# Two graph layers with residual layer norms on one core: the last super-block's rows two tiles at a time, ELU from one exponential, widths 272 and 784

## The chip, the cores and the metric

The kernel runs on 1 core of one Trainium2 chip. The metric is the device time of one execution in microseconds (us). The kernel before has a median of 2823.17 us over 3 runs (2817.13 to 2824.98).

A core has a matrix engine (TensorE, PE in the profile; its weight loads are PEld), a vector engine (VectorE, DVE), an activation engine (ScalarE, ACT), GpSimd (POOL) and SyncE (SP), which here only issues DMAs. The engines run side by side and are ordered by semaphores alone. SBUF is the on-chip memory of 128 partitions, PSUM holds the eight banks that matmuls write.

## The reference

```python
def _layernorm(x, axis=-1, eps=1e-05):
    m = jnp.mean(x, axis=axis, keepdims=True)
    v = jnp.var(x, axis=axis, keepdims=True)
    return (x - m) / jnp.sqrt(v + eps)

def _L0_gnn_ref(user_feat, item_feat, adj, W_item, b_item, W_user, b_user):
    h = item_feat @ W_item.T + b_item
    b = user_feat @ W_user.T + b_user
    return jax.nn.relu(adj @ h + b)

def _L1_gnn_ref(h, adj, W, a):
    Wh = h @ W
    Wh1 = Wh @ a[:OUT_DIM, :]
    Wh2 = Wh @ a[OUT_DIM:, :]
    e = jax.nn.leaky_relu(Wh1 + Wh2.T, negative_slope=ALPHA)
    attention = jax.nn.softmax(jnp.where(adj > 0, e, NEG_INF), axis=1)
    h_prime = attention @ Wh
    return jax.nn.elu(h_prime)

x = _layernorm(x + _L0_gnn_ref(x, item_feat, adj, ...))
x = _layernorm(x + _L1_gnn_ref(x, adj, W, a))
```

x is 10000 x 128, adj is 10000 x 10000, all in float32. ELU is max(v, 0) + exp(min(v, 0)) - 1.

## The kernel before

**Layer 1** goes over the rows of adj in 19 blocks of 512 and one of the last 272 rows, which is handled at a width of TW = 288 (a multiple of 32). For each block adj is loaded, transposed in 32 x 32 squares by DVE (line 575, one instruction for each half of a chunk of 8 steps), and contracted over 79 steps of 128 columns by PE (line 497). ACT takes the sign of the transposed chunk (line 876), DVE packs the signs to bits (lines 643, 649, 658), and a bit mask goes to DRAM. The normalised rows x1 of a block, and two scores for each row (t and s), are worked out in the middle of the next block's chunks (ACT line 894, DVE 579 to 630, PE 470 and 478) and stored to DRAM too.

**Between the layers** SP loads x1 again in another layout (line 357), then the t scores (line 351) and the s scores of the first super-block (line 372). DVE and ACT make from them the factors of the second layer (DVE lines 718 to 733, ACT 966 to 979).

**Layer 2** goes over the rows in 10 super-blocks of 1024 columns; the last, number 9, has KW = 512 + 288 = 800. In each step (79 of them) DVE makes 128 x width attention weights from the unpacked mask (line 820) and PE contracts them in two matmuls, the first of 512 columns (line 537), the second of the rest (line 538). Eight slots of weights lie between the two engines. A float32 matmul stands in the trace as two passes.

**The rows of a super-block** are finished in the middle of the next one: ACT copies both accumulators to SBUF (lines 1009, 1010), PE multiplies each tile of 128 rows with w_fin (line 525), which gives 128 columns of h' and one of the softmax's denominator. ACT copies the denominators (line 1016), DVE guards and inverts them (lines 759 to 764), makes their negative (766) and adds the mean row where a denominator is zero (773). ACT forms relu(-v) and relu(v) with scales -1/den and 1/den (lines 1025, 1029) and exp(-relu(-v)) in one instruction (1031). DVE puts ELU together (780), adds x1 (784), and takes statistics (788, 793); ACT takes the square root (1035), DVE the reciprocal and the scaled mean (799, 801); ACT writes the normalised rows (1041) and issues the store. The helpers are `quotient`, `row_stats2` and `scales2` on DVE, `out_products` on PE and `layer2` on ACT. For super-blocks 0 to 8 all this is called in chunks 2, 4 and 5 of the next super-block's loop. For super-block 9 nothing follows: the same helpers run once more after the last contraction, each over all of its 7 tiles.

The order on each engine is the order of the code; nothing is scheduled by a planner.

## Time and profile before

| | |
|---|---|
| median of 3 runs | 2823.17 us (2817.13 to 2824.98) |
| profiled execution | 2819.2 us, of which 2817.5 us from the first to the last instruction |
| mean granted TensorE clock | 0.992 of full speed |
| PE busy | 2760.2 us, 98% |
| DVE busy | 2428.4 us, 86% |
| ACT busy | 909.4 us, 32% |
| HBM read and written | 443.85 MB and 23.55 MB |

The profile is of one execution, which was 4 us shorter than the median. PE is busy in nearly every one of the page's 40 slices; the exceptions are the first one, the change from layer 1 to layer 2 near 1430 to 1447 us, and the end. A busy share is an average: the end of the program, where the engines work one after the other, is a stretch of 24 us in which the share of each is low and every wait counts. Times given from here on are those of the trace, counted from the first instruction.

### The profile page before, as it was taken

Reading aid. Unit: us, or ns where it says so; the run is one execution under the profiler, and the core shown is the slowest. Engines: PE = TensorE matmul, PEld = TensorE weight load, DVE = VectorE, ACT = ScalarE, POOL = GpSimd, SP = SyncE. Lnnn points to the kernel's source line nnn. Section 1 sums busy time; section 2 is a strip of 40 time slices with the busy share of each in tenths; the row PEclk is TensorE's granted clock in tenths of the full one; section 3 lists DMA queues with packets and bytes.
Section 4 is the critical chain, followed back from the end, with each engine's and each line's share of the span. In section 5 each row is a group of like instructions: output and inputs, shape, how many; then the busy total and the mean of one; then the engine's idle time right before and its main releaser. Section 6 shows DMA issues by size and latency. Waiting matters only on the chain. (4 is left out here: it accounts for less than half of the span.)

```text
span 2817.5 us, 22898 instructions
## 1 busy us (share of the span) xinstructions
PE 2760.2 (98%) x7034; PEld 1287.6 (46%) x7034; DVE 2428.4 (86%) x2622; ACT 909.4 (32%) x745; POOL 3.5 (0%) x33
## 2 busy tenths in 40 slices
PE   7999999999999999999989999999999999999996
PEld 5444444444444444444544444444444444444453
DVE  3888888888888888888888898989898989898995
ACT  2555555555555555555540010111111111111112
POOL 0000000000000000000000000000000000000000
PEclk9999999999999999999989999999999999999998
DMA  9999999999999999999880000000010101010000
GB/s 240 322 309 321 301 317 311 313 312 311 316 310 312 314 316 310 312 313 322 247 225 0 19 15 19 15 19 27 7 34 0 34 0 34 0 34 0 15 8 13
DMA packets 309573, 468.18 MB, mean 166 GB/s; under 512 B 17160, under 2 KB 144136, under 8 KB 309384
## 3 DMA queue, kind: packets, MB, share of 16 engines
q1 hardware_dynamic: 170776, 239.06, 29.7%
q10 hardware_dynamic: 138736, 228.41, 26.7%
q8 instruction: 26, 0.43, 0.1%
q14 instruction: 35, 0.29, 0.0%
HBM read 443.85 MB, written 23.55 MB: 166 GB/s over the span
## 5 line engine op out<-in xcount | busy, mean ns | idle before, releaser
L497 PE MATMUL bank<-adj_t,area_h 128*128 128x512 f32 (+1 forms) x3160 | 1340.6, 583 | 2.3 <-DVE adj_t L575 2.3
L575 DVE STREAM_TRANSPOSE adj_t<-area_r 128x2048 f32<-128x2048 f32 (+3 forms) x400 | 893.3, 2233 | 200.3 <-PE bank L497 100.6
L820 DVE SCALAR_TENSOR_TENSOR adj_t<-area_r,c_col,area_h 128x1024 f32<-128x1024 uint8 (+2 forms) x790 | 955.3, 1257 | 103.3 <-PE bank L538 102.0
L497 PEld LDWEIGHTS bank<-adj_t,area_h 128*128 128x128 f32 x3160 | 596.2, 190 | 709.9 <-issue 698.6
L876 ACT ACTIVATE mask_out<-adj_t 128x4096 uint8<-128x4096 f32 (+1 forms) x200 | 699.9, 3501 | 642.4 <-DVE packing L643 370.8
L537 PE MATMUL bank<-adj_t,area_r 128*128 128x512 f32 x1580 | 808.7, 593 | 8.8 <-DVE adj_t L820 8.8
L538 PE MATMUL bank<-adj_t,area_r 128*128 128x512 f32 (+1 forms) x1580 | 778.3, 574 | 0.0
L538 PEld LDWEIGHTS bank<-adj_t,area_r 128*128 128x128 f32 x1580 | 300.8, 190 | 379.0 <-issue 379.0
L537 PEld LDWEIGHTS bank<-adj_t,area_r 128*128 128x128 f32 x1580 | 299.8, 190 | 353.0 <-issue 319.8
L752 DVE TENSOR_TENSOR area_h<-area_p,bit_of 128x2048 uint32<-128x2048 uint32 (+1 forms) x100 | 221.2, 2212 | 0.0
L1009 ACT COPY area_h<-bank 128x512 f32<-128x512 f32 x10 | 5.9, 586 | 470.4 <-PE bank L538 470.4
L643 DVE SCALAR_TENSOR_TENSOR packing<-mask_out 128x512 uint32<-128x512 uint32 (+1 forms) x200 | 133.9, 670 | 2.7 <-ACT mask_out L876 2.7
L1025 ACT ACTIVATE area_h<-area_h,den 128x128 f32<-128x128 f32 (+1 forms) x79 | 24.2, 388 | 174.3 <-DVE area_h L773 174.3
L649 DVE SCALAR_TENSOR_TENSOR packing<-packing 128x256 uint32<-128x256 uint32 (+1 forms) x200 | 75.4, 377 | 0.0
L1041 ACT ACTIVATE area_s<-area_h,mean_r,rstd_o 128x128 f32<-128x128 f32 (+1 forms) x79 | 31.5, 481 | 96.3 <-DVE mean_r L801 96.3
L1035 ACT ACT_TABLE_LOAD x10 | 12.8, 1283 | 142.0 <-DVE mv L793 141.9
L658 DVE SCALAR_TENSOR_TENSOR packed<-packing 128x128 uint32<-128x128 uint32 (+1 forms) x200 | 49.4, 247 | 0.0
L1016 ACT COPY den<-bank 128x3 f32<-128x3 f32 (+2 forms) x30 | 2.9, 170 | 114.4 <-PE bank L525 114.4
L669 DVE TENSOR_TENSOR area_h<-bank,b_item_row 128x512 f32<-128x512 f32 (+1 forms) x20 | 12.6, 674 | 26.1 <-PE bank L446 26.1
L972 ACT ACT_TABLE_LOAD x8 | 10.3, 1283 | 58.2 <-DVE area_r L728 56.1
L623 DVE TENSOR_SCALAR area_s<-bank,mv,rstd_o 128x128 f32<-128x128 f32 (+1 forms) x79 | 27.0, 404 | 0.3
L470 PEld LDWEIGHTS bank<-z_right,area_s 128*128 128x128 f32 (+1 forms) x158 | 20.6, 190 | 10.4 <-issue 8.6
(106 smaller groups left out, 487.3 us busy)
## 6 DMA issues: line engine op xcount, KB each, us to landing
area_r<-in_adj_dram SPq DMA_DIRECT2D x312, 512.0 KB, 10.6
area_r<-in_adj_dram ACTq DMA_DIRECT2D x312, 512.0 KB, 11.0
area_r<-in_adj_dram SPq DMA_DIRECT2D x78, 480.0 KB, 8.7
area_r<-in_adj_dram ACTq DMA_DIRECT2D x78, 480.0 KB, 8.9
mask_scratch<-packed ACTq DMA_DIRECT2D x40, 320.0 KB, 9.3
area_p<-mask_scratch SPq DMA_DIRECT2D x20, 640.0 KB, 6.1
x_scratch<-area_s ACTq DMA_DIRECT2D x20, 256.0 KB, 8.3
area_h<-x_scratch SPq DMA_DIRECT2D x10, 512.0 KB, 4.0
```

The lines of the kernel that those rows point to most:

```text
L497: mm = nc.tensor.matmul(acc1[par][:, 0:width], h[:, c * SPC + s, :], adj_t[:, c % 2, s * width:(s + 1) * width], start=(c == 0 and s == 0) ...
L537: nc.tensor.matmul(acc2[par][0][:, 0:IB], awh[:, b, :], prob[:, slot, 0:IB], start=b == 0, stop=b == STEPS - 1)
L538: nc.tensor.matmul(acc2[par][1][:, 0:width - IB], awh[:, b, :], prob[:, slot, IB:width], start=b == 0, stop=b == STEPS - 1).then_inc(step_ ...
L575: nc.vector.transpose(dst, src).then_inc(half_turned, 1)
L623: last = nc.vector.tensor_scalar(x1_rows[0:m, t, :], bank[0:m, at:at + D], mv[0:m, t, 0:1], rstd_o[0:m, t:t + 1], ALU.subtract, ALU.mult)
L643: nc.vector.scalar_tensor_tensor(out=packs[:, 0:4, 0:w], in0=m[:, 0:4, :], scalar=4, in1=m[:, 4:8, :], op0=ALU.logical_shift_left, op1=ALU ...
L649: nc.vector.scalar_tensor_tensor(out=packs[:, 4:6, 0:w], in0=packs[:, 0:2, 0:w], scalar=2, in1=packs[:, 2:4, 0:w], op0=ALU.logical_shift_l ...
L658: nc.vector.scalar_tensor_tensor(out=packed[:, c // HC, at:at + w], in0=packs[:, 4, 0:w], scalar=1, in1=packs[:, 5, 0:w], op0=ALU.logical_ ...
L752: nc.vector.tensor_tensor(unpacked[:, c % 2, 0:n, 0:w], packed_in[:, par, c, None, 0:w].to_broadcast([P, n, w]), bit_of[:, 0:n, None].to_b ...
L820: nc.vector.scalar_tensor_tensor(out=prob[:, n, 0:width], in0=lhs, scalar=c_col[:, b:b + 1], in1=unpacked[:, c % 2, n, 0:width // 4].bitca ...
L876: nc.scalar.activation(mask_out[:, c % 2, 0:w], adj_t[:, c % 2, 0:w], ACT.Sign).then_inc(mask_made, 1)
L1041: last = nc.scalar.activation(o_out[0:m, t, :], quot[0:m, t * D:(t + 1) * D], ACT.Identity, bias=mean_r[0:m, t:t + 1], scale=rstd_o[0:m, t ...
```

## The change

1. KW is 512 + 272 = 784. The second matmul of each step of super-block 9 has 272 columns for 288, the weights that DVE makes 784 for 800, and a mask chunk's unpacking 8 x 196 words for 8 x 200. In layer 1's last block PE contracts 272 columns; DVE's transposes, ACT's signs and the packing stay at 288. Relu, residual and the third tile of z, its statistics and normalised rows (16 partitions for 32) follow.
2. In all super-blocks ELU is made as min(exp(v), 1) + relu(v) - 1. ACT runs Relu and Exp, 8 tiles each, with scale 1/den; relu(-v), the exponential over 1024 columns and the negative of 1/den (DVE line 766) are gone. DVE's `min, add` takes the place of `add, add`, and the addition of x1 becomes a scalar_tensor_tensor with -1.
3. Super-block 9's rows are finished in pairs of tiles, (0,1), (2,3), (4,5) and (6): PE starts on tiles 0 to 3 after the first of ACT's two copies and writes each pair to a PSUM bank of its own; DVE reads the denominators from PSUM, with no copy on ACT; ACT alternates Relu and Exp; DVE's ELU, residual and statistics go pair by pair, after the quotients of all pairs. Two activations on one column (lines 1120 and 1128) bring the exp and the sqrt tables in early. The last rows are written by DVE (tiles 0 to 3) and ACT (tiles 4 to 6), and stored by three DMAs, one of them from SP.

```diff
-    KW = IB + TW
+    KW = IB + TAIL
...
+            sp.wait_ge(pair_rows_dve, 1)
+            lo = (NK - 1) * SB
+            sp.dma_start(out[lo:lo + 4 * P, :].rearrange("(t p) d -> p t d", p=P), o_out[:, 0:4, :]).then_inc(rows_stored, 16)
...
-                        mm = nc.tensor.matmul(acc1[par][:, 0:width], h[:, c * SPC + s, :],
-                                              adj_t[:, c % 2, s * width:(s + 1) * width],
+                        mm = nc.tensor.matmul(acc1[par][:, 0:live], h[:, c * SPC + s, :],
+                                              adj_t[:, c % 2, s * width:s * width + live],
...
-            out_products(NK - 1, KW)
+            pe.wait_ge(quotients, NK - 1)
+            for g, tiles in last_pairs():
+                pe.wait_ge(sums_sb, 2 * NK - 1 if g < 2 else 2 * NK)
+                for t, m in tiles:
+                    mm = nc.tensor.matmul(ps_last[g][0:m, (t % 2) * OD:(t % 2 + 1) * OD], sums[:, t * P:t * P + m], w_fin[:, :],
+                                          start=True, stop=True)
+                mm.then_inc(pair_product, 1)
...
-                nc.vector.tensor_scalar(den[:, 4, 0:nt], den[:, 3, 0:nt], -1.0, None, ALU.mult).then_inc(den_steps, 1)
...
-                nc.vector.scalar_tensor_tensor(out=relu_p[:, 0:w], in0=exp_n[:, 0:w], scalar=-1.0, in1=relu_p[:, 0:w],
-                                               op0=ALU.add, op1=ALU.add).then_inc(elu_done, 1)
+                nc.vector.scalar_tensor_tensor(out=relu_p[:, 0:w], in0=exp_n[:, 0:w], scalar=1.0, in1=relu_p[:, 0:w],
+                                               op0=ALU.min, op1=ALU.add).then_inc(elu_done, 1)
...
-                nc.vector.tensor_tensor(quot[:, 0:w], relu_p[:, 0:w], x1_in[:, 0:w], ALU.add).then_inc(residual2_added, 1)
+                nc.vector.scalar_tensor_tensor(out=quot[:, 0:w], in0=relu_p[:, 0:w], scalar=-1.0, in1=x1_in[:, 0:w],
+                                               op0=ALU.add, op1=ALU.add).then_inc(residual2_added, 1)
...
+            def last_quotient(g, tiles):
+                dve.wait_ge(pair_product, g + 1)
+                lo, n = 2 * g, len(tiles)
+                d_in = ps_last[g][:, 0:n * OD].rearrange("p (t d) -> p t d", d=OD)[:, :, D:OD]
+                nc.vector.tensor_scalar(den[:, 1, lo:lo + n, None], d_in, 0.0, None, ALU.is_equal)
+                nc.vector.tensor_scalar(den[:, 2, lo:lo + n, None], d_in, LEAST, None, ALU.max).then_inc(pair_den, 1)
+                dve.wait_ge(pair_den, 3 * g + 1)
+                nc.vector.tensor_tensor(den[:, 2, lo:lo + n], den[:, 1, lo:lo + n], den[:, 2, lo:lo + n], ALU.max).then_inc(pair_den, 1)
+                dve.wait_ge(pair_den, 3 * g + 2)
+                nc.vector.reciprocal(den[:, 3, lo:lo + n], den[:, 2, lo:lo + n]).then_inc(pair_den, 1)
+                for t, m in tiles:
+                    at = (t % 2) * OD
+                    last = nc.vector.scalar_tensor_tensor(out=quot[0:m, t * D:(t + 1) * D], in0=wh_mean[0:m, :], scalar=den[0:m, 1, t:t + 1],
+                                                          in1=ps_last[g][0:m, at:at + D], op0=ALU.mult, op1=ALU.add)
+                last.then_inc(pair_quotient, 1)
+
+            def last_stats(g, tiles):
+                mine = slice(2 * g * D, (2 * g + len(tiles)) * D)
+                dve.wait_ge(pair_exp, g + 1)
+                nc.vector.scalar_tensor_tensor(out=relu_p[:, mine], in0=exp_n[:, mine], scalar=1.0, in1=relu_p[:, mine],
+                                               op0=ALU.min, op1=ALU.add).then_inc(pair_elu, 1)
...
-                    last = nc.scalar.activation(exp_n[0:m, mine], quot[0:m, mine], ACT.Relu, scale=den[0:m, 4, t:t + 1])
-                last.then_inc(relu_halves, 1)
+                    nc.scalar.activation(relu_p[0:m, mine], quot[0:m, mine], ACT.Relu, scale=den[0:m, 3, t:t + 1])
                 for t, m in tiles_of(width):
                     mine = slice(t * D, (t + 1) * D)
-                    nc.scalar.activation(relu_p[0:m, mine], quot[0:m, mine], ACT.Relu, scale=den[0:m, 3, t:t + 1])
-                act.wait_ge(relu_halves, k + 1)
-                nc.scalar.activation(exp_n[:, 0:w], exp_n[:, 0:w], ACT.Exp, scale=-1.0).then_inc(exp_done, 1)
+                    last = nc.scalar.activation(exp_n[0:m, mine], quot[0:m, mine], ACT.Exp, scale=den[0:m, 3, t:t + 1])
+                last.then_inc(exp_done, 1)
...
+            nc.scalar.activation(table_warm[:, 1:2], eps_col[:, :], ACT.Exp)
+            for g, tiles in last_pairs():
+                act.wait_ge(pair_quotient, g + 1)
+                for t, m in tiles:
+                    mine = slice(t * D, (t + 1) * D)
+                    nc.scalar.activation(relu_p[0:m, mine], quot[0:m, mine], ACT.Relu, scale=den[0:m, 3, t:t + 1])
+                    last = nc.scalar.activation(exp_n[0:m, mine], quot[0:m, mine], ACT.Exp, scale=den[0:m, 3, t:t + 1])
+                last.then_inc(pair_exp, 1)
+            nc.scalar.activation(table_warm[:, 2:3], eps_col[:, :], ACT.Sqrt)
```

ACT at the end of the program, before the change. The names in these rows: area_h holds the sums, quotients, relu(v), exp and x1, area_s the finished rows, den the denominators.

```order
L1009 COPY area_h<-bank 128x512
L1010 COPY area_h<-bank 128x288
L1016 COPY den<-bank 128x3 x2
L1016 COPY den<-bank 128x1
L1025 ACTIVATE area_h<-area_h,den 128x128 x6
L1025 ACTIVATE area_h<-area_h,den 32x128
L1029 ACTIVATE area_h<-area_h,den 128x128 x6
L1029 ACTIVATE area_h<-area_h,den 32x128
L1031 ACT_TABLE_LOAD
L1031 ACTIVATE area_h<-area_h 128x896
L1035 ACT_TABLE_LOAD
L1035 ACTIVATE std_o<-mv,eps_col 128x7
```

The same stretch after the change; lines 1125 and 1126 (Relu and Exp) alternate for seven tiles.

```order
L1077 COPY area_h<-bank 128x512
L1078 COPY area_h<-bank 128x272
L1120 ACT_TABLE_LOAD
L1120 ACTIVATE table_warm<-eps_col 128x1
L1125 ACTIVATE area_h<-area_h,den 128x128
L1126 ACTIVATE area_h<-area_h,den 128x128
...
L1125 ACTIVATE area_h<-area_h,den 16x128
L1126 ACTIVATE area_h<-area_h,den 16x128
L1128 ACT_TABLE_LOAD
L1128 ACTIVATE table_warm<-eps_col 128x1
L1132 ACTIVATE std_o<-mv,eps_col 128x7
L1137 ACTIVATE area_s<-area_h,mean_r,rstd_o 128x128 x2
```

The three copies of denominators and the wide exponential are gone, the exp table's load stands right behind the copies of the sums, and there are two table loads as before.

DVE at the end of the program, before the change.

```order
L764 RECIPROCAL den<-den 128x7
L766 TENSOR_SCALAR den<-den 128x7
L773 SCALAR_TENSOR_TENSOR area_h<-wh_mean,den,bank 128x128 x6
L773 SCALAR_TENSOR_TENSOR area_h<-wh_mean,den,bank 32x128
L780 SCALAR_TENSOR_TENSOR area_h<-area_h 128x896
L784 TENSOR_TENSOR area_h<-area_h 128x896
L788 BN_STATS stats<-area_h 128x6 x6
```

The same work after the change: the last pair's quotient, the first pair's statistics and the last pair's, and the end.

```order
L870 TENSOR_SCALAR den<-bank 128x1
L871 TENSOR_SCALAR den<-bank 128x1
L873 TENSOR_TENSOR den<-den 128x1
L875 RECIPROCAL den<-den 128x1
L878 SCALAR_TENSOR_TENSOR area_h<-wh_mean,den,bank 16x128
L885 SCALAR_TENSOR_TENSOR area_h<-area_h 128x256
L888 SCALAR_TENSOR_TENSOR area_h<-area_h 128x256
L893 BN_STATS stats<-area_h 128x6 x2
...
L888 SCALAR_TENSOR_TENSOR area_h<-area_h 128x128
L893 BN_STATS stats<-area_h 16x6
L905 BN_AGGR mv<-stats 128x2 x6
L912 TENSOR_SCALAR area_s<-area_h,rstd_o,mean_r 128x128 x4
```

One chain of five small operations for all tiles became four chains of four, two wide operations became eight of 256 and 128 columns, and four tiles of the final rows moved to DVE.

## Rows read from the trace of the kernel before

**Rows 1.** Windows: stretch, PE busy, PEld, DVE, ACT, POOL, clock, DMA share, GB/s

```profile
1862.00:1998.00 136.00, 136.00 (x330) 61.24 (x329) 124.91 (x123) 13.62 (x33) 0.00 (x0) 1.00 0.07 18
2794.00:2818.00 24.00, 1.94 (x14) 1.55 (x14) 7.12 (x30) 11.64 (x30) 0.00 (x0) 0.64 0.06 17
```

**Rows 2.** Timeline, start of super-block 9: start, us, engine, line, operation, idle before

```profile
2685.74 0.58 ACT L1009 COPY area_h<-bank 128x512 f32<-128x512 f32 x1 [47.43 <-PE bank L538]
```

**Rows 3.** Timeline, two of super-block 9's matmuls, of 288 and 512 columns

```profile
2791.62 0.65 PE L538 MATMUL bank<-adj_t,area_r 128*128 128x288 f32 x2
2792.11 1.02 PE L537 MATMUL bank<-adj_t,area_r 128*128 128x512 f32 x2
```

**Rows 4.** Waits, super-block 9: total us, times, longest

```profile
DVE adj_t L820 <- PE bank L538: 5.8, 13, 1.9
```

**Rows 5.** Timeline, layer 1's last block and the change of layers

```profile
1408.66 15.74 PE L497 MATMUL bank<-adj_t,area_h 128*128 128x288 f32 x64
1415.89 0.43 DVE L575 STREAM_TRANSPOSE adj_t<-area_r 128x256 f32<-128x256 f32 x1
1425.54 0.24 ACT L919 COPY ts_row<-bank 8x128 f32<-8x128 f32 x1
1431.83 0.50 ACT L894 ACTIVATE area_s<-bank,b_user_col 128x288 f32<-128x288 f32 x1 [2.91 <-PE bank L497]
1439.25 0.24 DVE L718 STREAM_TRANSPOSE t_cols<-t_blocks 128x64 f32<-128x64 f32 x1 [1.99 <-DMA t_blocks<-t_scratch]
1440.49 0.75 DVE L728 TENSOR_SCALAR area_r<-area_r,shift 128x1024 f32<-128x1024 f32 x1 [0.82 <-DMA area_r<-s_scratch]
```

**Rows 6.** Timeline, from the last contraction to the last store

```profile
2793.65 0.59 ACT L1009 COPY area_h<-bank 128x512 f32<-128x512 f32 x1 [43.88 <-PE bank L538]
2794.59 1.94 PE L525 MATMUL bank<-w_fin,area_h 128*128 128x129 f32 x14 [0.98 <-ACT area_h L1010]
2796.57 0.29 ACT L1016 COPY den<-bank 128x3 f32<-128x3 f32 x3 [2.03 <-PE bank L525]
2796.89 0.17 DVE L759 TENSOR_SCALAR den<-den 128x7 f32<-128x7 f32 x1 [12.93 <-ACT den L1016]
2797.37 0.20 DVE L764 RECIPROCAL den<-den 128x7 f32<-128x7 f32 x1
2797.68 1.88 DVE L773 SCALAR_TENSOR_TENSOR area_h<-wh_mean,den,bank 128x128 f32<-128x128 f32 x7
2799.59 2.15 ACT L1025 ACTIVATE area_h<-area_h,den 128x128 f32<-128x128 f32 x7 [2.73 <-DVE area_h L773]
2803.80 1.28 ACT L1031 ACT_TABLE_LOAD   x1
2805.09 0.95 ACT L1031 ACTIVATE area_h<-area_h 128x896 f32<-128x896 f32 x1
2806.07 1.09 DVE L780 SCALAR_TENSOR_TENSOR area_h<-area_h 128x896 f32<-128x896 f32 x1 [6.51 <-ACT area_h L1031]
2807.20 1.09 DVE L784 TENSOR_TENSOR area_h<-area_h 128x896 f32<-128x896 f32 x1
2808.39 1.44 DVE L788 BATCH_NORM_STATS2 stats<-area_h 128x6 f32<-128x128 f32 x7
2809.93 0.56 DVE L793 BATCH_NORM_AGGREGATE mv<-stats 128x2 f32<-128x6 f32 x7
2810.53 0.30 ACT L1035 ACTIVATE std_o<-mv,eps_col 128x7 f32<-128x7 f32 x1 [3.19 <-DVE mv L793]
2811.30 2.80 ACT L1041 ACTIVATE area_s<-area_h,mean_r,rstd_o 128x128 f32<-128x128 f32 x7 [0.47 <-DVE mean_r L801]
2814.54 0.56 ACTq L1052 DMA_DIRECT2D out_dram<-area_s  x1
```

**Rows 7.** Groups by form after 1440 us: busy us, mean ns, idle before

```profile
L773 DVE SCALAR_TENSOR_TENSOR area_h<-wh_mean,den,bank 128x128 f32<-128x128 f32 x78 | 21.0, 341 | 0.0
L623 DVE TENSOR_SCALAR area_s<-bank,mv,rstd_o 128x128 f32<-128x128 f32 x2 | 0.7, 406 | 0.0
```

More of the change, by code:

```diff
@@ L151, in resnorm_two_graph_layers @@
         ps_top = banks[7]
+        ps_last = banks[4:8]
         weights_loaded = sem("weights_loaded")
@@ L258, in tiles_of, with last_pairs @@
             return [(t, min(P, width - t * P)) for t in range(-(-width // P))]
+        def last_pairs():
+            tiles = tiles_of(KW)
+            return [(g, tiles[2 * g:2 * g + 2]) for g in range(-(-len(tiles) // 2))]
         def load_adjacency(eng, k, u, width, quarters):
@@ L480, in contract @@
             def contract(k, par, width, first):
+                live = width if width == IB else TAIL
                 pe.wait_ge(x_loaded, 32 * (k + 1))
@@ L705, in _ @@
             blocks(dve, transposes)
-            residual(NB, TW)
+            residual(NB, TAIL)
             pack2(NB, NC - 2, TW)
             pack3(NB, NC - 2, TW)
-            row_stats1(NB, TW)
-            scores(NB, TW)
+            row_stats1(NB, TAIL)
+            scores(NB, TAIL)
             dve.wait_ge(t_max_taken, NB + 1)
@@ new lines, in last_stats @@
+            def last_stats(g, tiles):
[3 more added lines that the diff above has]
+                                               op0=ALU.min, op1=ALU.add).then_inc(pair_elu, 1)
+                dve.wait_ge(pair_elu, g + 1)
+                nc.vector.scalar_tensor_tensor(out=quot[:, mine], in0=relu_p[:, mine], scalar=-1.0, in1=x1_in[:, mine],
+                                               op0=ALU.add, op1=ALU.add).then_inc(pair_residual, 1)
+                dve.wait_ge(pair_residual, g + 1)
+                nc.vector.nop(nofuse=True)
+                for t, m in tiles:
+                    last = nc.vector.bn_stats(stats[0:m, t, :], quot[0:m, t * D:(t + 1) * D])
+                last.then_inc(pair_stats, 1)
@@ new lines, in _ @@
+            dve.wait_ge(rows_ready, NK - 1)
+            for g, tiles in last_pairs():
+                last_quotient(g, tiles)
+            dve.wait_ge(x1_loaded, 16 * NK)
+            for g, tiles in last_pairs():
+                last_stats(g, tiles)
+            dve.wait_ge(pair_stats, len(last_pairs()))
+            nc.vector.nop(nofuse=True)
+            for t, m in tiles_of(KW):
+                last = nc.vector.bn_aggr(mv[0:m, t, :], stats[0:m, t, :])
+            last.then_inc(norm2_moments, 1)
@@ L848, in _ @@
+            scales2(NK - 1, KW)
+            dve.wait_ge(norm2_steps, 2 * NK)
+            dve.wait_ge(rows_stored, 32 * (NK - 1))
+            nc.vector.nop(nofuse=True)
+            for t, m in tiles_of(KW)[0:4]:
+                last = nc.vector.tensor_scalar(o_out[0:m, t, :], quot[0:m, t * D:(t + 1) * D], rstd_o[0:m, t:t + 1], mean_r[0:m, t:t + 1],
+                                               ALU.mult, ALU.add)
+            last.then_inc(pair_rows_dve, 1)
         @block.scalar
@@ L956, in _ @@
             layer1(NB, 1, TW, False, 0)
-            relu(NB, 1, TW)
-            deviations(NB, TW)
-            nc.scalar.activation(table_warm[:, :], eps_col[:, :], ACT.Exp)
+            relu(NB, 1, TAIL)
+            deviations(NB, TAIL)
+            nc.scalar.activation(table_warm[:, 0:1], eps_col[:, :], ACT.Exp)
             def columns(part):
@@ L1056, in _ @@
             super_blocks(act, layer2)
-            act.wait_ge(rows_stored, 32 * NK)
+            nc.scalar.activation(table_warm[:, 1:2], eps_col[:, :], ACT.Exp)
+            for g, tiles in last_pairs():
+                act.wait_ge(pair_quotient, g + 1)
+                for t, m in tiles:
+                    mine = slice(t * D, (t + 1) * D)
[3 more added lines that the diff above has]
+            nc.scalar.activation(table_warm[:, 2:3], eps_col[:, :], ACT.Sqrt)
+            nt = len(tiles_of(KW))
+            act.wait_ge(norm2_moments, NK)
+            act.wait_ge(norm2_steps, 2 * (NK - 1))
+            nc.scalar.activation(std_o[:, 0:nt], mv[:, 0:nt, 1:2].rearrange("p t o -> p (t o)"), ACT.Sqrt,
+                                 bias=eps_col[:, 0:1]).then_inc(norm2_deviations, 1)
+            act.wait_ge(rows_stored, 32 * (NK - 1))
+            act.wait_ge(norm2_steps, 2 * NK)
+            for t, m in tiles_of(KW)[4:]:
+                last = nc.scalar.activation(o_out[0:m, t, :], quot[0:m, t * D:(t + 1) * D], ACT.Identity, bias=mean_r[0:m, t:t + 1],
+                                            scale=rstd_o[0:m, t:t + 1])
+            last.then_inc(pair_rows, 1)
+            lo, full = (NK - 1) * SB, (N - (NK - 1) * SB) // P
+            act.wait_ge(pair_rows, 1)
+            act.dma_start(out[lo + 4 * P:lo + full * P, :].rearrange("(t p) d -> p t d", p=P), o_out[:, 4:full, :]).then_inc(rows_stored, 16)
+            act.dma_start(out[lo + full * P:N, :], o_out[0:N - lo - full * P, full, :]).then_inc(rows_stored, 16)
+            act.wait_ge(rows_stored, 32 * NK + 16)
 _INS = ['x', 'adj', 'L0_gnn_item_feat', 'L0_gnn_W_item', 'L0_gnn_b_item', 'L0_gnn_W_user', 'L0_gnn_b_user', 'L1_gnn_W', 'L1_gnn_a']
```

46 lines of the change are left out of this document (24 added, 22 removed).

## The prediction

> **What bounds the kernel now.** I read the windows first. In the middle of layer 2 PE is busy for the whole stretch, 136.00 of 136 us, and DVE for 124.91; in the last 24 us PE is busy for 1.94, DVE for 7.12 and ACT for 11.64 [rows 1]. So there are two kinds of stretch: where PE sets the pace only its own columns count, and at the end every instruction of a serial chain counts, whoever runs it.
>
> Then the pace of super-block 9: its sums are ready at 2793.65 [rows 6], those of super-block 8 at 2685.74 [rows 2], which is 107.91 us. From the matmul rows, two passes of 288 columns take 2792.11 - 2791.62 = 0.49 us, and a lone pass's length past the next one's start goes out of 0.65 and 1.02 alike, so two passes of 512 take 0.49 + (1.02 - 0.65) = 0.86 at most [rows 3]. 79 steps of 0.49 + 0.86 = 1.35 are 106.7 us; with the products of super-block 8 between them (16 passes, some 1.95, as the 14 of [rows 6] take 1.94) this is 108.6, the measured time to 0.7, which is what rounding by 0.01 in a step makes of 79. PE never waits there, and DVE waited for PE, 5.8 us in 13 places [rows 4].
>
> Last, the timeline after 2793.65 [rows 6]. Its time zero below is 2793.65; the trace ends at 2817.50, so the tail is 23.85 us: copies and products to 2.92, denominators to 4.03, quotients to 5.94, both relus to 10.15, a table load and exp to 12.42, ELU, residual, statistics to 16.88, square root and scales to 17.65, rows to 20.48, stores to 23.85.
>
> **Middle super-blocks: 0.** ACT does 16 activations of about 0.31 (2.15 / 7, [rows 6]), 4.9 us, for 16 such and an exponential of 1024 columns; it loses one long instruction and sits idle for over 40 us in each super-block ([rows 2], before the copy). DVE loses one small operation (0.17, like line 759 of [rows 6]) in 9 places, and exchanges a tensor_tensor for a scalar_tensor_tensor of the same length, 1.09 and 1.09 [rows 6]. PE is the pace there [rows 1], so neither shows. The cover would be gone if DVE's own work filled 136 us; it fills 124.91.
>
> **Super-block 9's width: -2.1 us.** Each of 158 passes loses 16 columns. The slope from 288 to 512 columns is (0.43 - 0.245) / 224 = 0.83 ns a column, so 16 x 0.83 x 158 = 2.1 us. A lower bound comes from the 129-column pass: 1.94 / 14 = 0.139 [rows 6], a slope of (0.245 - 0.139) / 159 = 0.67 and 1.7 us. I take 2.1, the slope of the neighbours. DVE keeps up: its weights narrow too (16 of 800 columns, 1 ns each by the slope below, 1.3 us over 79), against 5.8 us of slack that shrinks by 2.1.
>
> **Layer 1's width: -0.3 us.** By PE alone it is the same 2.1 us. But from chunk 5 on DVE, which keeps its 288, is as late as PE. PE starts line 497's row at 1408.66 [rows 5]; a chunk of 8 steps takes 8 x 0.49 = 3.9, so it wants chunk 6 at 1416.4; the last transposed square of chunk 6 is there at 1415.89 + 0.43 = 1416.32 [rows 5]. The margin is 0.1 us. A PE faster by 0.2 in each chunk runs into DVE's weights, and gains back only what DVE gains by being released earlier, some 1 us of 2.1. And the end of this contraction (1431.83, line 894) isn't what layer 2 waits for: DVE stood 1.99 us before line 718 for the t scores' DMA and 0.82 before line 728 for the s scores' [rows 5]. Those start from the store behind line 919 (1425.54), which follows chunk 7, and then it is DMAs that decide. I give this 0.3, the shift of DVE's chain up to chunk 7 as far as I can follow it; the bounds are 2.1 (all of it comes through) and -0.5 (the DMAs meet differently; the 0.82 wait is the nearest row to such a shift).
>
> **The tail: -6.6 us.** Step by step, from zero:
> The first copy ends at 0.59 and PE starts at 0.64, not at 0.94. Four passes: 1.94 less ten of the 14 at a pitch of 0.128 is 0.66, and 0.04 to the reader, so the first pair is there at 1.34 (bounds 0.56 for 4 x 0.139, and 1.94).
> DVE's quotient of a pair: line 759 to line 764 took 2797.37 - 2796.89 = 0.48 with both compares, the maximum and the hand-offs. The trace has a two-column read from PSUM nowhere; below it lies the 0.17 of line 759 from SBUF, above it the 0.341 of a 128-column one from PSUM [rows 7]. I take 0.17, since both have a few columns, and keep 0.17 more for each pair as the upper end. The additions need no reciprocal, so they start some 0.12 after it starts, at 0.27 each (1.88 / 7): 0.48 + 0.12 + 0.54 = 1.14 for a pair, 0.87 for the last. DVE is through at 1.34 + 3 x 1.14 + 0.87 = 5.63, where before it was through at 5.94. So much for the early start: four chains eat nearly all of it.
> ACT starts at 2.6. Its exp table (1.28) loads from 0.9 to 2.2, behind the second copy, while it waits for DVE. 14 activations of 0.307 end at 6.9. Before, they ended at 10.15 and the table and exp at 12.42.
> DVE's statistics start at 5.63 and never wait for ACT: pair 1 is exponentiated at 3.9, the last at 6.9. The length of a scalar_tensor_tensor: 1.09 at 896 columns [rows 6] and 0.341 at 128 [rows 7] give 0.975 ns a column and 0.216 for each instruction. 256 columns take 0.466. A pair: 0.466 + 0.04 + 0.466 + 0.10 + 2 x 0.206 (1.44 / 7) = 1.48, with the gaps between lines 780, 784 and 788; the last, of one tile, 0.341 + 0.04 + 0.341 + 0.10 + 0.28 = 1.10. 5.63 + 3 x 1.48 + 1.10 = 11.17.
> Aggregates 0.10 + 0.56: 11.83. Square root 0.02 + 0.30, its table long loaded: 12.15. Reciprocal, scaled mean and hand-offs 0.47 (before line 1041): 12.62.
> Rows: ACT's three at 2.80 / 7 = 0.40, with 0.05 for the last's end: 13.87. DVE's four of some 0.25 (nearest row 0.406 from PSUM, [rows 7]; from SBUF 1024 columns take 0.75, [rows 5]) are done at 13.7, at 14.3 by the upper bound; SP's store then goes out no later than ACT's second.
> Stores: ACT's second was issued at 20.89 and the trace ended 2.96 later. Now it is issued at 13.87 + 0.03 + 0.41 = 14.31, so the tail ends at 17.3. 23.85 - 17.3 = 6.6 (6.55). Bounds: 5.0, if the denominators cost 0.17 more in each of 4 pairs and 9 new hand-offs 0.1 each; 7.5, if hand-offs overlap and quotients take only their 7 x 0.27.
>
> Splitting wide DVE work is what speaks against this change. The rows say 0.216 us for each instruction beside the columns, so the two 896-wide operations (2.18) become eight that sum to 3.48. The Trainium skill (VectorE: DVE Perf Modes, The TRN2 errata — SBUF-src ops pay a fixed extra latency per instruction) says the same more strongly: many small tiles pay the fixed latency each time, and one should tile at 512 elements or more. Its formula for a float32 two-tensor operation, (N + 151) / 0.96 ns, gives an estimate of 0.42 and 0.29 us for 256 and 128 columns, 3.12 for the eight; by it the tail would be 0.4 shorter than I say. No row here has the 256-column form.
>
> **Sum.** 0 + 2.1 + 0.3 + 6.6 = 9.0 us. The profiled execution, 2819.2 us, would take 2810.2. It lies 4 us under the median, so from 2823.17 the forecast is 2814.2. About 0.3% (8.5 us) is what a measurement of this kernel can tell from no change; the forecast lies just past it.
>
> **Rivals.**
> A. The pairs pay less. For it: DVE alone runs from 1.34 to 12.6 without a pause, so each 0.1 on its 30 dependent operations is paid in full, and the denominators' read is new. Against it: all hand-offs were measured in the same chain at 0.02 to 0.10. The tail gives 4.5, the sum is 6.9: 2816.3.
> B. Layer 1's 2.1 comes through whole, if the DMAs in front of lines 718 and 728 move with PE and not with DVE. Against it: the margin of 0.1 at chunk 6. 9.0 + 1.8 = 10.8: 2812.4.
> C. Super-block 9 becomes DVE's: PE's steps shorten, DVE's slack goes, and the 2.1 is not paid out. For it: DVE had only 5.8 us to spare, and its unpacking and the rows of super-block 8 fall into the same stretch. Against it: DVE narrows as well. 6.9: 2816.3.
> D. Slower: ACT alternates Relu and Exp seven times. If the two needed different tables, 13 loads of 1.28 would follow the first: the exponentials end at 6.9 + 16.6 = 23.5, and from there the last pair's statistics to the end take 17.3 - 10.1 = 7.2, so the tail is 30.7, 6.9 longer than before, and with 2.4 gained elsewhere the time is 2827.7, slower by 4.5 us. It decides from ten loads on ((3.2 + 9.0) / 1.28). Against it: line 1025's Relu ran with no load ahead of it, after a square root, and the load stood before line 1031's Exp [rows 6]; and the instruction rows of the change hold two loads in the tail. The Trainium skill (ScalarE: Activation LUTs, What ACT_TABLE_LOAD costs) prices a switch at 2.66 us, a load of 1.283 and a drain of 1.38; by it this rival would be 22.5 us slower, at 2845.7. The trace shows the load of 1.28 and then Exp 0.01 later, without such a drain.
>
> **How the numbers follow.** The forecast 0.61, A 0.15, B 0.12, C 0.07, D 0.04, and 0.01 that nothing changes. Of the forecast's 0.61 two thirds lie past 8.5 us (its own spread is 8.0 to 10.0, and two medians of three runs, with 8 us between the extremes of one, differ by chance by a few us): 0.40. B adds 0.11, A and C some 0.04. Faster by over 0.3%: 0.55. Within 0.3%: 0.41. Slower by over 0.3%: 0.04. The unknown terms together span a gain of 6.2 (5.0 + 1.7 - 0.5) to 11.7 (7.5 + 2.1 + 2.1), which is 2811.5 to 2817.0 from the median; with the runs' own 4 us about it, the range is 2807.5 to 2821.
>
> **What would show it.** The contraction's second matmul pitched 0.013 shorter a pass, and super-block 9 at 105.8 us between its copies. The first matmul of layer 2 only a few tenths earlier, with DMA waits before the transposes of t scores and the cap of the s scores still there, the first of them longer. In the tail: DVE unbroken from about 1.3 to 12.6 us after the first copy, pairs 1.14 and 1.48 us apart, ACT through with its exponentials at 6.9, both table loads behind waits, and 17.3 us to the end. Idle time on DVE there, a load between Relu and Exp, or a PE that waits for weights in super-block 9 would each break a step; a middle super-block in which PE's passes don't follow each other as closely as before would break the zero.

## The result and the profile after

The changed kernel takes 2808.16 us (median of 7 runs, 2806.64 to 2812.81); the kernel before, on the same chip and over 7 runs, 2819.01 (2814.37 to 2824.98). The ratio is 0.9963, interval 0.9954 to 0.9972: faster by 0.37%, some 10.4 us. The forecast was 9.0 us, taken off a median of 2823.17 us over 3 runs, which lies 4.2 above the median over 7.

The windows of a middle super-block and of the end, as [rows 1] (PE, PEld, DVE, ACT, POOL busy, clock, DMA share, GB/s):

```profile
1858.00:1994.00 136.00, 136.00 (x330) 61.33 (x329) 124.78 (x122) 13.31 (x33) 0.00 (x0) 1.00 0.06 18
2788.00:2805.00 17.00, 2.04 (x15) 1.52 (x14) 10.20 (x51) 9.60 (x24) 0.00 (x0) 0.65 0.09 24
```

The middle is as it was. In the tail DVE is busy for 10.2 us of 17, where it was for 7.1 of 24: the tail became DVE's.

The timeline of the copies that open super-block 9's contraction and its rows, with the waits of DVE for PE between them (against [rows 2, 4] and the first of [rows 6]):

```profile
2682.38 0.58 ACT L1077 COPY area_h<-bank 128x512 f32<-128x512 f32 x1 [47.10 <-PE bank L555]
2788.18 0.58 ACT L1077 COPY area_h<-bank 128x512 f32<-128x512 f32 x1 [43.10 <-PE bank L555]
```

```profile
DVE adj_t L842 <- PE bank L555: 5.3, 12, 1.9
```

2788.18 - 2682.38 is 105.80 us for 107.91. DVE still waits for PE, 5.3 us in 12 places. The 5.8 in 13 places of [rows 4] take in one wait that lies ahead of the stretch; cut at the two copies, the kernel before has 5.3 in 12 places as well. DVE is busy for 91.15 of the 105.80 us, where it was for 92.98 of 107.91.

Layer 1's last block and the change of layers, as [rows 5] (timeline: start, us, what, idle before):

```profile
1414.40 7.79 PE L514 MATMUL bank<-adj_t,area_h 128*128 128x272 f32 x32 [0.49 <-DVE adj_t L598]
1423.51 0.24 ACT L987 COPY ts_row<-bank 8x128 f32<-8x128 f32 x1
1429.21 0.49 ACT L962 ACTIVATE area_s<-bank,b_user_col 128x272 f32<-128x272 f32 x1 [2.51 <-PE bank L514]
1434.42 0.23 DVE L741 STREAM_TRANSPOSE t_cols<-t_blocks 128x64 f32<-128x64 f32 x1
1437.63 0.75 DVE L751 TENSOR_SCALAR area_r<-area_r,shift 128x1024 f32<-128x1024 f32 x1 [2.60 <-DMA area_r<-s_scratch]
1443.92 2.05 PE L554 MATMUL bank<-adj_t,area_r 128*128 128x512 f32 x2 [8.97 <-DVE adj_t L842]
```

The first row is PE's new wait for DVE at chunk 6, 0.49 us. Layer 2's start still waits for a DMA, now only that of the s scores (2.60). Before, layer 2's first matmul was this row, 14.94 us behind the relu of [rows 5]:

```profile
1446.77 1.19 PE L537 MATMUL bank<-adj_t,area_r 128*128 128x512 f32 x1 [8.78 <-DVE adj_t L820]
```

The tail, as [rows 6]:

```profile
2788.91 1.90 PE L574 MATMUL bank<-w_fin,area_h 128*128 128x129 f32 x14 [0.77 <-ACT area_h L1077]
2789.07 1.28 ACT L1120 ACT_TABLE_LOAD   x1
2789.70 0.16 DVE L870 TENSOR_SCALAR den<-bank 128x2 f32<-128x2 f32 x1 [11.02 <-PE bank L574]
2790.74 0.15 DVE L870 TENSOR_SCALAR den<-bank 128x2 f32<-128x2 f32 x1
...
2793.33 0.32 DVE L878 SCALAR_TENSOR_TENSOR area_h<-wh_mean,den,bank 16x128 f32<-16x128 f32 x1
2793.58 0.41 DVE L885 SCALAR_TENSOR_TENSOR area_h<-area_h 128x256 f32<-128x256 f32 x1
2794.02 0.42 DVE L888 SCALAR_TENSOR_TENSOR area_h<-area_h 128x256 f32<-128x256 f32 x1
2794.55 0.49 DVE L893 BATCH_NORM_STATS2 stats<-area_h 128x6 f32<-128x128 f32 x2
2794.67 0.38 ACT L1126 ACTIVATE area_h<-area_h,den 16x128 f32<-16x128 f32 x1
2794.95 0.41 DVE L885 SCALAR_TENSOR_TENSOR area_h<-area_h 128x256 f32<-128x256 f32 x1
2795.07 1.28 ACT L1128 ACT_TABLE_LOAD   x1
...
2799.38 0.30 ACT L1132 ACTIVATE std_o<-mv,eps_col 128x7 f32<-128x7 f32 x1 [2.82 <-DVE mv L905]
2800.21 1.26 ACT L1137 ACTIVATE area_s<-area_h,mean_r,rstd_o 128x128 f32<-128x128 f32 x3 [0.53 <-DVE mean_r L823]
2800.26 1.11 DVE L912 TENSOR_SCALAR area_s<-area_h,rstd_o,mean_r 128x128 f32<-128x128 f32 x4
2801.94 0.49 ACTq L1143 DMA_DIRECT2D out_dram<-area_s  x1
```

From 2789.70 to the aggregates DVE shows no idle time; a pair of quotients takes 1.04 us (the two L870 rows), a pair of statistics 1.37 (the two L885 rows). ACT ends its exponentials at 2795.05 and waits 2.82 for the moments. The trace ends at 2804.9.

Cut at the same six events, the two profiles give this (us; the stages are differences of rows like those above):

| stage | before | after |
|---|---|---|
| start of layer 1's last block | 1391.66 | 1390.29 |
| that block, up to its relu | 40.17 | 38.92 |
| relu to layer 2's first matmul | 14.94 | 14.71 |
| super-block 0 | 139.75 | 139.23 |
| each of super-blocks 1 to 8 | 137.40 | 137.40 |
| super-block 9 | 107.91 | 105.80 |
| tail | 23.85 | 16.72 |
| span | 2817.5 | 2804.9 |

The span is given to 0.1 us, and the tail is counted to its end, so a tail is good to 0.05 us and a difference of two to 0.1. The spans differ by 12.6 us. 1.25 + 2.11 + 7.13 = 10.5 of it are the block, super-block 9 and the tail. The rest, 1.4 + 0.2 + 0.5, lies in stages that the experiments show to differ between any two executions. 10.5 is what the ratio says (10.4).

### The profile page after: what moved, and what is told of

It is laid out like the page before. It is cut to its first block, busy times and chain, and to the rows that moved or that the text cites. A ratio compares the mean times of both kernels' runs of the same rounds, so it can differ in the third digit from the quotient of the medians.

```text
span 2804.9 us, 22893 instructions
## 1 busy us (share of the span) xinstructions
PE 2757.1 (98%) x7034; PEld 1291.7 (46%) x7034; DVE 2427.5 (87%) x2634; ACT 898.5 (32%) x730; POOL 3.5 (0%) x33
## 4 chain that ended last, share of the span: by engine, by line
PE 96%; DMA 2%; DVE 1%; issue 0%; ACTq 0%; ACT 0%; SPq 0%; DVEq 0%
PE bank L514 46%; PE bank L554 24%; PE bank L555 23%; DMA area_r<-in_adj_dram 1%; PE bank L512 1%; PE bank L486 1%; PE bank L542 1%; DMA area_p<-in_L_gnn_item_feat_dram 1%; DVE adj_t L598 0%; PE bank L502 0%; PE bank L462 0%; ACTq L292 0%; DMA s_scratch<-ts_row 0%; PE bank L454 0%; DMA b_user_col<-in_L_gnn_b_user_dram 0%
## 5 line engine op out<-in xcount | busy, mean ns | idle before, releaser
L1095 ACT ACTIVATE area_h<-area_h,den 128x128 f32<-128x128 f32 x72 | 22.0, 388 | 168.4 <-DVE area_h L794 168.4
L1109 ACT ACTIVATE area_s<-area_h,mean_r,rstd_o 128x128 f32<-128x128 f32 x72 | 28.7, 481 | 95.6 <-DVE mean_r L823 95.6
L692 DVE TENSOR_TENSOR area_h<-bank,b_item_row 128x512 f32<-128x512 f32 (+1 forms) x20 | 12.6, 674 | 25.9 <-PE bank L462 25.9
L462 PE MATMUL bank<-w_t,area_p 128*128 128x128 f32 x158 | 23.5, 314 | 2.5 <-ACT area_p L934 2.5
```

Source lines behind the costliest of these rows:

```text
L1109: last = nc.scalar.activation(o_out[0:m, t, :], quot[0:m, t * D:(t + 1) * D], ACT.Identity, bias=mean_r[0:m, t:t + 1], scale=rstd_o[0:m, t ...
```

## The experiments

All times are of the stages just named, each from one profiled execution. The kernels groups_of_3, groups_of_1, no_warm and rows_by_act ran once each, so that only their stages are compared, not their whole times. None of these kernels leaves out any of the computation.

### The kernel before, a second time (before_again)

> The kernel before, a second time. It tells how far the stages of two executions of the same instructions differ. Theory (deterministic stages): layer 2's super-blocks 137.40 us, super-block 9 107.91, the tail 23.85 again, each to 0.1; layer 1's last block (from its first matmul to relu) 40.2 to 0.2. Rival (the DMAs between the layers vary by themselves): from relu of the last block to layer 2's first matmul 14.9 us before; if this differs by 1 us or more here, the change's 0.2 there is chance.

No edit. Ratio to before 1.0002 (0.9992 to 1.0012). The block took 40.17, super-block 9 107.91, the tail 23.85: as before to what the rows resolve. Relu to layer 2 took 14.15 for 14.94, super-block 0 139.98 for 139.75, and the last block began at 1394.72 for 1391.66. So the first theory holds for what PE, DVE and ACT pace. The change of layers does vary: its 0.79 is short of the 1 us that the rival named, but over three times the 0.2 by which the change differs there. Differences under 1 us there, or 3 us at the start, mean nothing.

### Layer 1's width alone (layer1_width)

```diff
+                live = width if width == IB else TAIL
...
-                        mm = nc.tensor.matmul(acc1[par][:, 0:width], h[:, c * SPC + s, :],
-                                              adj_t[:, c % 2, s * width:(s + 1) * width],
+                        mm = nc.tensor.matmul(acc1[par][:, 0:live], h[:, c * SPC + s, :],
+                                              adj_t[:, c % 2, s * width:s * width + live],
```

> The kernel before, with 272 for 288 columns in PE's contraction of layer 1's last block alone. Theory 1 (DVE shares the pace from chunk 5 on): PE's block is 1.2 to 1.4 us shorter, not 2.1, with one wait of PE for DVE's transpose of about 0.5 us near chunk 6; layer 2's first matmul comes 0.3 to 1.5 us earlier counted from the block's first matmul. Rival (all of PE's saving comes through): 2.1 us and no wait. The total: 0.3 to 1.5 us faster, ratio 0.9995 to 0.9999, inside the noise; super-blocks and tail as before.

Measured: the block takes 38.92 us, 1.25 shorter and not 2.1, with a wait of 0.49 for DVE at chunk 6; relu to layer 2 14.20; super-block 9 107.91, tail 23.86. Ratio 0.9998 (0.9989 to 1.0007), which can't tell 1.25 us from nothing. Theory 1's block holds. From the block's first matmul, layer 2's first comes 53.12 us later, 1.99 earlier than in the profile of before and 1.20 earlier than in before_again; the theory had 0.3 to 1.5, and one pair of profiles can't decide it. On whether the block's 1.25 reaches layer 2: in the four profiles at a width of 288 (both of before, old_widths and elu_only), the distance from relu is 14.94, 14.15, 15.29 and 15.38; in the six at 272 with SP's order unchanged (after, this one, groups_of_3, groups_of_1, no_warm, rows_by_act) 14.71, 14.20, 14.86, 15.34, 15.79 and 14.11. The means, 14.94 and 14.84, don't differ, while one group varies by 1.7. Counted from the block's first matmul, layer 2's comes at 54.3 to 55.5 us in the four, 55.1 on average, and at 53.0 to 54.7 in the six, 53.8 on average: 1.35 earlier. So nothing of the 1.25 is seen to be given back, though with this spread a few tenths could be.

### Pairs and ELU with the old widths (old_widths)

```diff
-    KW = IB + TAIL
+    KW = IB + TW
...
-                live = width if width == IB else TAIL
+                live = width
```

> The changed kernel with widths 288 and 800 again in both layers: pairs and ELU alone. Theory: super-block 9 is 107.9 us again, the tail is 16.7 us, so it is about 7.1 us faster than before (ratio 0.9975), and slower than the full change by 2.1 + 1.3 = 3.4. Rival (the pairs are worth less and the widths more): super-block 9 differs from 107.9, or the tail from 16.7.

Super-block 9 took 107.91, the block 40.17 and the tail 16.69. Ratio to before 0.9974 (0.9965 to 0.9983), 7.3 us. The theory holds in each stage, and by the two ratios this kernel is 3.1 us slower than the full change, for 3.4. The widths' share of super-block 9 is 2.11, and the tail's gain doesn't depend on them.

### ELU alone (elu_only)

```diff
-                nc.vector.tensor_scalar(den[:, 4, 0:nt], den[:, 3, 0:nt], -1.0, None, ALU.mult).then_inc(den_steps, 1)
...
-                nc.scalar.activation(exp_n[:, 0:w], exp_n[:, 0:w], ACT.Exp, scale=-1.0).then_inc(exp_done, 1)
+                    last = nc.scalar.activation(exp_n[0:m, mine], quot[0:m, mine], ACT.Exp, scale=den[0:m, 3, t:t + 1])
```

> The kernel before with ELU from one exponential in all super-blocks, tail not in pairs, no early table load. Theory: nothing in the middle (super-blocks 137.40 us). In the tail relu(-v)'s place is taken by 7 exponentials of 0.31 and the 896-column exponential (0.98) and DVE's negative (0.2) go: the tail is 1.2 us shorter, 22.7. The exp table's load of 1.28 stays on the path, between Relu and Exp. Rival (the middle gains from DVE's lost instruction): super-blocks under 137.3.

Ratio 1.0003 (0.9993 to 1.0012). The tail was 22.78, 1.07 shorter; super-blocks 1 to 8 at 137.40. Its timeline, with the table load between Relu and Exp:

```profile
2802.62 2.15 ACT L1023 ACTIVATE area_h<-area_h,den 128x128 f32<-128x128 f32 x7 [2.49 <-DVE area_h L770]
2804.78 1.28 ACT L1026 ACT_TABLE_LOAD   x1
2806.07 2.15 ACT L1026 ACTIVATE area_h<-area_h,den 128x128 f32<-128x128 f32 x7
2808.25 1.09 DVE L777 SCALAR_TENSOR_TENSOR area_h<-area_h 128x896 f32<-128x896 f32 x1 [5.67 <-ACT area_h L1026]
```

The theory's 1.2 was about right, and the rival, a gain in the middle, is out. So of the tail's 7.13 some 1.07 are ELU's, and 6.06 come from the pairs and what goes with them: the early start of PE, the denominators without a copy, the table loads moved, the rows shared by two engines. One exponential of 896 columns (0.95) was cheaper than seven (2.15), but one of the two passes of Relu (2.13, from 2801.66 on before) is gone.

### How fine the split is (groups_of_3, groups_of_1)

```diff
-            return [(g, tiles[2 * g:2 * g + 2]) for g in range(-(-len(tiles) // 2))]
+            return [(g, tiles[3 * g:3 * g + 3]) for g in range(-(-len(tiles) // 3))]
```

(and `tiles[g:g + 1]`, with a PSUM bank for each tile, in the other).

> The changed kernel with the last rows in groups of three tiles (0-2, 3-5, 6) for pairs. Theory (a fixed cost for each DVE instruction, which the split pays): one group less, so one denominator chain (0.50 us of pitch) and two wide operations (0.2 fixed each and their gaps of 0.03 and 0.10) less, 1.0 to 1.1 us; against it DVE starts 0.26 later, on a group of 6 passes. Sum: the tail is 0.8 shorter, 15.9 us for 16.72. Rival (overlap of the engines is what the split buys): the tail is longer, 17 us or more, since DVE then waits for ACT.

> The changed kernel with the last rows tile by tile, each in a PSUM bank of its own. Theory (fixed cost): three groups more, so three more denominator chains (0.50 each) and six more operations on a tile (about 0.17 of pitch each beyond the columns, and gaps of 0.13 a group), less 0.26 of earlier start: the tail is 2.3 to 3.0 us longer, 19.0 to 19.7. Rival (overlap): no longer than 16.7.

The tails were 16.06 and 19.37, for 16.72 in pairs: 0.66 shorter and 2.65 longer. Rows of both, from the last pieces of DVE's work on a group of three and on single tiles:

```profile
2796.28 0.56 DVE L885 SCALAR_TENSOR_TENSOR area_h<-area_h 128x384 f32<-128x384 f32 x1
2796.87 0.56 DVE L888 SCALAR_TENSOR_TENSOR area_h<-area_h 128x384 f32<-128x384 f32 x1
2797.53 0.68 DVE L893 BATCH_NORM_STATS2 stats<-area_h 128x6 f32<-128x128 f32 x3
2798.13 0.54 DVE L885 SCALAR_TENSOR_TENSOR area_h<-area_h 128x384 f32<-128x384 f32 x1
```

```profile
2796.94 0.28 DVE L885 SCALAR_TENSOR_TENSOR area_h<-area_h 128x128 f32<-128x128 f32 x1
2797.25 0.29 DVE L888 SCALAR_TENSOR_TENSOR area_h<-area_h 128x128 f32<-128x128 f32 x1
2797.64 0.29 DVE L893 BATCH_NORM_STATS2 stats<-area_h 128x6 f32<-128x128 f32 x1
2797.86 0.27 DVE L885 SCALAR_TENSOR_TENSOR area_h<-area_h 128x128 f32<-128x128 f32 x1
```

Three tiles go by in 1.85 us in one group (2796.28 to 2798.13) and at 0.92 each alone (2796.94 to 2797.86), 2.76. The fixed-cost theory holds (it had 0.8 shorter and 2.3 to 3.0 longer), and pairs are finer than is best. By line 888 the operation takes 0.29, 0.42, 0.56 and, as line 784, 1.09 us at 128, 256, 384 and 896 columns. The Trainium skill (VectorE: DVE Perf Modes, The TRN2 errata — SBUF-src ops pay a fixed extra latency per instruction) gives (N + 151) / 0.96 ns for a float32 tensor_tensor addition and calls it exact at 512 and 2048 columns. Worked out at these four widths, that is an estimate of 0.29, 0.42, 0.56 and 1.09; the traces agree at all four, three of them with a scalar_tensor_tensor.

### The early table loads (no_warm)

```diff
-            nc.scalar.activation(table_warm[:, 1:2], eps_col[:, :], ACT.Exp)
...
-            nc.scalar.activation(table_warm[:, 2:3], eps_col[:, :], ACT.Sqrt)
```

> The changed kernel without the two activations that bring the tables in early. Theory: the exp table's load then stands behind the first Relu or before it, 1.28 us later than now, but DVE doesn't wait for ACT (in the profile after, the first pair's exponentials end at 2792.1 and DVE turns to them at 2793.6), so 1.28 is hidden down to 0.2; the sqrt table's load stands at the end of ACT's exponentials as now if the load runs ahead of the wait, else 1.28 on the path. So 16.7 or 18.0 us, by where the second load falls. Rival (each Relu-Exp switch needs a load): 13 more loads in the trace.

The tail was 16.80, 0.08 longer, which is no more than the span resolves. Its timeline, around each load:

```profile
2794.38 0.40 ACT L1124 ACTIVATE area_h<-area_h,den 128x128 f32<-128x128 f32 x1 [1.81 <-DVE area_h L878]
2794.78 1.28 ACT L1125 ACT_TABLE_LOAD   x1
2796.08 0.40 ACT L1125 ACTIVATE area_h<-area_h,den 128x128 f32<-128x128 f32 x1
...
2800.00 1.28 ACT L1130 ACT_TABLE_LOAD   x1
2802.99 0.30 ACT L1130 ACTIVATE std_o<-mv,eps_col 128x7 f32<-128x7 f32 x1 [1.72 <-DVE mv L905]
```

There is one load for Exp and none between the later Relu and Exp, and the square root's load ran ahead of its wait by itself. What hides the exp table's load is that DVE first makes all quotients, not the warming.

### The last rows by ACT alone (rows_by_act)

```diff
-            for t, m in tiles_of(KW)[4:]:
+            for t, m in tiles_of(KW):
                 last = nc.scalar.activation(o_out[0:m, t, :], quot[0:m, t * D:(t + 1) * D], ACT.Identity, bias=mean_r[0:m, t:t + 1],
```

(without DVE's four tiles, and with SP's store behind ACT's rows).

> The changed kernel with all seven tiles of the final rows written by ACT. Theory: four activations more at 0.387 each, and SP's store waits for them too: the tail is 1.5 us longer, 18.3 us. Rival (the stores' landing sets the end, whoever writes the rows): under 0.5 longer.

The tail was 18.28, 1.56 longer, as four activations of 0.387 each are: the theory holds, and its rival is out. The trace ends 2.9 us behind the last store's issue, as after the change (2.96).

### The s scores' load first (s_row_early, s_row_unpack)

Here the stage that the forecast called decided by DMAs is tried by itself.

```diff
             load_right(0)
+            sp.wait_ge(half_turned, last + 2 * 8)
+            sp.dma_start(f_row[:, 0:SB], s_dram[:, 0:SB].to_broadcast([P, SB])).then_inc(s_loaded[0], 16)
             sp.wait_ge(t_stored_dram, 16 * NB)
```

> The changed kernel with SP issuing the load of the s scores' first 1024 columns ahead of its wait for the t scores' store, no longer behind the t loads. Theory (this load is what layer 2's start waits for, 0.8 to 2.9 us in six profiles): DVE's wait before its cap goes, and the distance from relu to layer 2's first matmul falls from 14.2 to 15.4 us to 12 to 13; the total is 1.5 to 2.5 us shorter than the change, ratio to before 0.9955. Rival (the t loads then land later by as much, as they share the queue): the wait moves in front of the t scores' transpose and the distance stays.

In the second, `unpack(0, 0, SB, 0)` is moved ahead of `capped(0)`.

> The same, and DVE unpacks the first mask chunk (2.27 us) before the cap of the s scores in place of just before the first weights. Theory (the chain on DVE is serial there, so the order of two of its pieces costs nothing once no DMA is waited for): as s_row_early, to 0.3 us. Rival (the unpacking fills a wait for the DMA): 1 to 2 us shorter than s_row_early.

Relu to layer 2 took 16.37 and 16.38 us, longer than in any profile without the edit. Timeline of s_row_early:

```profile
1439.57 0.49 ACT L962 ACTIVATE area_s<-bank,b_user_col 128x272 f32<-128x272 f32 x1 [2.51 <-PE bank L514]
1449.18 0.24 DVE L741 STREAM_TRANSPOSE t_cols<-t_blocks 128x64 f32<-128x64 f32 x1 [4.33 <-DMA t_blocks<-t_scratch]
1449.63 0.75 DVE L751 TENSOR_SCALAR area_r<-area_r,shift 128x1024 f32<-128x1024 f32 x1
```

The wait for the s scores went and one of 4.33 us for the t scores came in its place. The rival was right and worse than it said. The order of the unpacking made no difference, as its theory had it. Ratios to before: 0.9973 (0.9962 to 0.9983), where the theory had 0.9955, and 0.9962 (0.995 to 0.9975); neither is better than the change.

### Small transfers ahead of large ones (small_first)

Groups of three, and SP's order between the layers: 8 of 32 steps of x1, then the t scores, the s scores, and only then the other 24 steps and the masks of super-block 1.

```diff
-                lo, hi = ((0, S1 // 2), (S1 // 2, S1), (S1, STEPS))[part]
+                lo, hi = ((0, 2 * SG), (S1 // 2, S1), (S1, STEPS), (2 * SG, S1 // 2))[part]
...
             load_mask(0, 0)
-            load_mask(1, 1)
...
             sp.dma_start(f_row[:, 0:SB], s_dram[:, 0:SB].to_broadcast([P, SB])).then_inc(s_loaded[0], 16)
+            load_right(3)
             load_right(1)
...
             sp.dma_start(f_row[:, SB:NP], s_dram[:, SB:NP].to_broadcast([P, NP - SB])).then_inc(s_loaded[1], 16)
+            load_mask(1, 1)
```

> The changed kernel with groups of three tiles at the end, and between the layers only what layer 2's start needs ahead of the t and s scores' loads: 8 of 32 steps of x1 go first, the other 24 and the masks of super-block 1 (1.3 MB) behind the s scores' load. Theory (the t scores' store and load and the s scores' load are slow because 2 MB of x1 and 2.5 MB of masks stand in the same DMA engines): the DVE waits before the t scores' transpose and the cap (2.6 to 5 us in seven profiles) fall under 1 us together, and relu to layer 2's first matmul falls from 14.1 to 16.4 to about 12.5; with 0.66 from the groups the ratio to before is 0.9950 to 0.9955. Rival (these small DMAs are slow by themselves, whatever is ahead of them): the distance stays at 14 to 15, the ratio at 0.996.

2803.54 us, ratio 0.9944 (0.9931 to 0.9958). Relu to layer 2 took 12.49 us, the tail 16.05:

```profile
1436.51 0.49 ACT L963 ACTIVATE area_s<-bank,b_user_col 128x272 f32<-128x272 f32 x1 [2.51 <-PE bank L515]
1441.83 0.23 DVE L742 STREAM_TRANSPOSE t_cols<-t_blocks 128x64 f32<-128x64 f32 x1
1442.69 0.75 DVE L752 TENSOR_SCALAR area_r<-area_r,shift 128x1024 f32<-128x1024 f32 x1
1449.00 2.05 PE L555 MATMUL bank<-adj_t,area_r 128*128 128x512 f32 x2 [6.37 <-DVE adj_t L843]
```

Neither DVE row has a DMA wait left. The theory holds: the same loads are early enough once less stands ahead of them. Even the stores of the scores land sooner: SP, which waits for them, issues the t loads 35.1 us behind the block's first matmul, where the other profiles have 38.6 to 42.3. Which of the two, the 24 steps of x1 or the masks, mattered more was not tried apart. This version is clearly faster than the kernel before. Against the change, the stages say faster (2.2 us between the layers and 0.66 in the tail); the ratios don't decide it, as their intervals (0.9931 to 0.9958, and 0.9954 to 0.9972 for the change) overlap.

## Why the prediction was right

**Direction, size and reason.** It said 9.0 us, faster, from three terms; the ratio says 10.4, inside the 6.2 to 11.7 that its bounds gave for the gain. Two terms hold in mechanism and size; the third, layer 1's, was too small by a factor of four, which costs little in the sum.

**Middle, 0.** Right, to the last digit: 137.40 us a super-block in every profile, with DVE's instruction lost or not (elu_only).

**Super-block 9, 2.1.** Measured 2.11 with all else equal (after against old_widths). The slope between 288 and 512 columns was the right neighbour to take it from, not that down to 129. Rival C is out: DVE waits 5.3 us for PE, as it did between the same two copies before. The slack didn't shrink, as the forecast had it, because it was never only 5.8 us: DVE sat idle for 14.9 us of super-block 9 before (107.91 less 92.98) and for 14.7 after.

**The tail, 6.6.** Measured 7.13. The shape was right: DVE without a break, exponentials done long before, table loads hidden, the end 2.96 us behind the last store's issue. Some sizes were off, in both directions, so part of the agreement is luck. PE began 0.73 after the copy, not 0.64, and the first pair came at 1.52, not 1.34. Against that, a pair of quotients took 1.04 for 1.14 and a pair of statistics 1.37 for 1.48, since 256 columns take 0.41 to 0.42 us and not 0.466. That price was drawn from line 773, which reads PSUM and a scalar from SBUF, as if it were the SBUF form; the formula that I set beside it, and didn't take, gives 0.42. The denominators' read from PSUM cost 0.16, the lower of the two bounds. Rival A is out.

**Layer 1, 0.3.** This is the step that failed in size. The block itself went as described: 1.25 of 2.1 (the forecast had some 1), with PE stopped by DVE at chunk 6. That DMAs decide from there on was right too: in all ten profiles with the old order of loads DVE waits for the s scores before its cap, and layer 2's first matmul follows the cap's start by 6.28 to 6.29 us (1440.49 to 1446.77 before, 1437.63 to 1443.92 after). What was wrong is that this path would move by 0.3 only. Its parts move with the block. The copy of the scores at chunk 7 comes 33.88 us behind the block's first matmul before (1425.54 - 1391.66) and 33.22 after, 0.66 earlier. SP's t loads go out at 41.4 us on average in the four profiles at 288 and at 40.5 in the six at 272; the single pair of before and after, 40.2 and 40.6, points the other way and is chance. Layer 2's first matmul comes at 55.1 and 53.8. The term should have been 1.25, or the 1.35 of these averages, where any two profiles can differ by 1.7. The step confused a stage that isn't fixed with one that swallows gains. The sign named for it failed as well: the first DMA wait should have grown, and it is gone after the change, as it is in before_again without any change. How much of the shift comes from the copy, how much from SP's other waits for DVE's transposes, is open. Rival B, the whole 2.1, is out too: the block can't give it.

**Rival D** is out: one exp load in the tail, and no more in no_warm. Nor is there a drain behind the load: it ends at 2790.35, and the activation starts at 2790.36.

**The base.** The forecast time, 2814.2, is 6 us above the result, of which 4.2 are the first median of before (2823.17 over 3 runs, 2819.01 over 7), 1.5 the two terms above and the rest scatter. The result lies only 0.7 us above the range's lower end, 2807.5. That is the base's doing: the spread of the three runs, 8 us, had warned of it, and the gain itself lies well inside its bounds.

## What to carry to other kernels

When rows are finished in groups to overlap engines, price the fixed cost of each instruction on the engine that will then have no idle time, here DVE at some 0.16 us each and 0.5 for a short dependent chain, and choose the group from that: three tiles beat two, and one lost 2.65 us. Read a price from the same form, source memory and scalar kind, not from the nearest width. And where small transfers gate a stage, look at what is queued ahead of them before moving them among themselves: swapping two gating loads moved the wait; deferring 24 of 32 steps of x1 and the next super-block's masks behind them removed it. Last, that a stage varies doesn't mean that it swallows what the stage ahead of it gains: look first for a row that stays where it was.
